# Full attention of a language-model tower: sums packed into one PSUM bank, a third bank for maxima, and splits dealt out anew

**Trace summary.** The page is one execution under the profiler, slowest core; times in us unless marked ns, Lnnn a source line. Parts: engine busy times, 40 slices in busy tenths (PEclk is TensorE's granted clock), DMA queues, the critical chain, the costliest instruction groups (busy, mean ns, idle before and its releaser), DMA issues.

```text
span 2880.1 us, 46537 instructions
## 1 busy us (share of the span) xinstructions
PE 2116.3 (73%) x11683; PEld 1200.4 (42%) x11683; DVE 1914.1 (66%) x3877; ACT 1129.3 (39%) x1904; POOL 1243.1 (43%) x1372
## 2 busy tenths in 40 slices
PE   2559967489777699999996529935599999336762
PEld 1447734367534323333331329922244444135551
DVE  3935463745445588888885724438699999678782
ACT  1325533235533145555554114412144444314551
POOL 5300020300111278888886562445355554637144
PEclk9879968789888699999998669957699999667995
DMA  3555320745302611121113323214322222512342
GB/s 82 205 148 120 84 62 12 271 109 123 99 13 99 212 37 40 40 50 41 40 41 98 120 80 94 85 33 161 99 58 59 52 61 52 131 38 86 104 113 71
DMA packets 224369, 253.58 MB, mean 88 GB/s; under 512 B 31643, under 2 KB 157628, under 8 KB 223739
## 3 DMA queue, kind: packets, MB, share of 16 engines
q1 hardware_dynamic: 215004, 232.95, 28.5%
q0 software_dynamic: 9216, 18.89, 2.5%
HBM read 128.58 MB, written 122.33 MB: 87 GB/s over the span
## 4 chain that ended last, share of the span: by engine, by line
PE 43%; DVE 20%; issue 12%; POOL 8%; DMA 6%; SPq 4%; ACT 3%; DVEq 2%; POOLq 1%; ACTq 1%; PEldq 0%
PE bank L1160 6%; PE bank L1090 6%; PE bank L1154 6%; PE bank L1126 4%; PE bank L1146 3%; PE bank L1859 3%; DVE work L1269 3%; POOL rows_scr L1717 2%; DVE work L467 2%; DMA work<-work 2%; PE bank L1457 2%; POOL work L659 2%; PE bank L1464 2%; SPq L950 2%; POOL work L1726 2%
## 5 line engine op out<-in xcount | busy, mean ns | idle before, releaser
L1222 ACT ACTIVATE work<-bank 128x1024 f32<-128x1024 f32 (+2 forms) x704 | 522.8, 743 | 645.1 <-PE bank L1126 342.8
L1269 DVE TENSOR_REDUCE work<-bank 128x1 f32<-128x512 f32 (+1 forms) x896 | 530.6, 627 | 83.0 <-PE bank L1090 62.6
L921 POOL TENSOR_TENSOR r_work<-work 128x1024 fp32r<-128x1024 f32 (+4 forms) x256 | 425.1, 1660 | 239.2 <-ACT work L1222 238.8
L1090 PE MATMUL bank<-work 96*128 96x512 bf16 (+1 forms) x896 | 335.1, 377 | 57.1 <-DMA work<-v_scr 45.0
L921 DVE TENSOR_TENSOR r_work<-work 128x1024 fp32r<-128x1024 f32 (+3 forms) x256 | 297.7, 1163 | 21.2 <-ACT work L1222 19.8
L1160 PE MATMUL bank<-r_work,vr_all 128*64 128x512 f32 (+1 forms) x896 | 297.2, 402 | 0.0
L1154 PE MATMUL bank<-work 128*64 128x512 bf16 (+1 forms) x896 | 276.5, 378 | 27.7 <-ACT work L1235 22.7
L1126 PE MATMUL bank<-work 99*128 99x512 bf16 (+1 forms) x896 | 269.6, 362 | 0.5 <-ACT work L1222 0.5
L1266 DVE TENSOR_REDUCE work<-bank 96x4 f32<-96x512 f32 x192 | 131.7, 687 | 152.6 <-PE bank L1085 147.0
L1726 POOL DMA_INDIRECT work<-made_scr,work x128 | 128.2, 1002 | 224.7 <-DMA made_scr<-work 157.7
L659 POOL TENSOR_TENSOR work<-work 128x352 bf16<-128x352 f32 (+2 forms) x80 | 90.7, 1134 | 267.9 <-DVE work L786 267.9
(11 more groups left out here) (259 smaller groups left out, 4280.0 us busy)
## 6 DMA issues: line engine op xcount, KB each, us to landing
z_scr<-work SPq DMA_DIRECT2D x384, 64.0 KB, 2.0
work<-z_scr SPq DMA_DIRECT2D x96, 256.0 KB, 4.0
work<-k_stack SPq DMA_DIRECT2D x32, 444.0 KB
work<-q_stack SPq DMA_DIRECT2D x32, 432.0 KB
work<-rows_scr SPq DMA_DIRECT2D x108, 128.0 KB, 2.4
made_scr<-work SPq DMA_DIRECT2D x108, 128.0 KB
work<-q_stack SPq DMA_DIRECT2D x64, 192.0 KB
work<-k_stack SPq DMA_DIRECT2D x64, 192.0 KB
```

Of the source, the lines that this page charges most:

```text
L921: eng.tensor_tensor(R["rest"][t % 4][:, lo:T], R["p"][t % 4][:, lo:T], R["high"][t % 4][:, lo:T], ALU.subtract).then_inc(S[name], 1)
L1090: last = pe.matmul(o[:, 0:w], R["q"][0:sr, j, t * P:(t + 1) * P], R["k"][0:sr, j, k0:k0 + w], start=True, stop=True)
L1222: act.activation(o, x, ACT.Exp, scale=SCALE).then_inc(S["exp"], 1)
L1269: ins = v.tensor_reduce(R["mh"][:, j % 4, t, k0 // CH:k0 // CH + 1], o[:, 0:w], AX_X, ALU.max)
```

**Timings so far.**

| what | value |
|---|---|
| time, median of 3 runs | 2878.65 us |
| profiled execution: its own time, its span | 2881.81 us, 2880.1 us |
| TensorE busy over the span | 2116.3 us (73%) |
| VectorE busy | 1914.1 us (66%) |
| GpSimd busy | 1243.1 us (43%) |
| ScalarE busy | 1129.3 us (39%) |
| stretch 1400 to 1500 us, inside the full attention: TensorE, VectorE, ScalarE, GpSimd busy | 98.95, 88.92, 54.39, 82.87 us |
| granted TensorE clock in that stretch | 1.00 |
| rows of the chain that ended last by engine | TensorE 43%, VectorE 20%, issue 12%, GpSimd 8% |

**Computes.**

```
q, k, v = (xyz[0], xyz[1], xyz[2])
scores = jnp.einsum('bhqc,bhkc->bhqk', q * scale, k)
attn = jax.nn.softmax(scores, axis=-1)
z = jnp.einsum('bhqk,bhkc->bhqc', attn, v).transpose(0, 2, 1, 3).reshape(b, l, c)
z = z @ w_end + b_end
return input_x + z
```

**Modification.** In the full attention alone, the weights of the value products become 128 columns wide: the 64 columns of values and ones stand between two blocks of 64 zero columns. The first half of the queries takes values and zeros, the second zeros and values, and all add into one bank of 128 partitions. The bank that this leaves becomes a third one for the maxima. One copy of 128x512 takes the sums out, and one store writes them. GpSimd makes the rests of steps 1, 2, 4, 5 and 7, VectorE those of 0, 3 and 6. In the splits of maxima and values ScalarE makes the casts and GpSimd the subtractions; GpSimd also fills the zero blocks before the first item.

```diff
-REST_FULL = "vpvpvpvp"
+REST_FULL = "vppvppvp"
...
+            def split_rest(i, j):
+                rest, part = split_parts(R, g, j)
+                pool.wait_ge(S["chain"], at(3 * (first(g, l) + g["slots"] * i + j) + 1))
+                settled(pool)
+                pool.tensor_tensor(rest, rest, part[0], ALU.subtract).then_inc(S["chain"], 1)
...
             def body(i, j, ahead, more):
+                i1, j1 = i + (j + 1) // g["slots"], (j + 1) % g["slots"]
+                i2, j2 = i + (j + 2) // g["slots"], (j + 2) % g["slots"]
                 for t in range(g["steps"]):
+                    if more and t == 1 and g["late"]:
+                        split_rest(i1, j1)
                     if g["rest"][t] == "p":
                         make_rest(pool, S, l, g, i, j, t)
                     if more and t == 1 and g["late"]:
-                        split(i + (j + 1) // g["slots"], (j + 1) % g["slots"])
-                    if ahead and t == (0 if g["mode"] == "window" else 5):
-                        values(i + (j + 2) // g["slots"], (j + 2) % g["slots"])
+                        split_last(i1, j1)
...
+                    if ahead and g["mode"] != "window" and t == 5:
+                        value_rest(i2, j2)
+                    if ahead and g["mode"] != "window" and t == 7:
+                        value_last(i2, j2)
...
+                constant(R["vr"][:, :, :, 2 * HD:3 * HD], 0.0)
+                constant(R["vr"][:, :, :, 3 * HD:], 1.0)
+                for wide in (R["vb_wide"], R["vr_wide"]):
+                    constant(wide[:, :, :, 0:Z_ROWS], 0.0)
+                    constant(wide[:, :, :, 2 * Z_ROWS:], 0.0)
...
+                def sums(half, c0):
+                    if g["packed"]:
+                        return bank[:, 7, :], slice((1 - half) * Z_ROWS, (3 - half) * Z_ROWS)
+                    return bank[0:Z_ROWS, 6 + half, c0 - half * CH:CH], slice(0, Z_ROWS)
...
-                    pe.matmul(bank[0:Z_ROWS, 6 + half, c0 - half * CH:CH], R["vb"][:, j % 4, t, :],
-                              R["high"][t % 4][:, c0:c1], start=(t == 0), stop=(g["mode"] == "causal"),
-                              skip_group_check=True)
+                    o, columns = sums(half, c0)
+                    pe.matmul(o, R["vb_wide"][:, j % 4, t, columns],
+                              R["high"][t % 4][:, c0:c1], start=(t == 0 and (half == 0 or not g["packed"])),
+                              stop=(g["mode"] == "causal"), skip_group_check=True)
...
-                    ins = act.activation(z, bank[0:Z_ROWS, 6:8, :].rearrange("p a b -> p (a b)"), ACT.Copy)
+                    ins = act.activation(R["z"][:, j % 2, :], bank[:, 7, :], ACT.Copy)
...
             def body(i, j, ahead, more):
                 for t in range(g["steps"]):
                     if more or t + g["ahead"] < g["steps"]:
                         exp(*following(i, j, t, g["ahead"], g["steps"], g["slots"]))
                     if g["mode"] == "window" or t == g["steps"] - 1:
                         sums(i, j, t)
+                    if more and t == 0 and g["late"]:
+                        split_high(i1, j1)
+                    if more and t == 1 and g["late"]:
+                        split_middle(i1, j1)
+                    if ahead and t == 4 and g["mode"] != "window":
+                        value_high(i2, j2)
+                    if ahead and t == 6 and g["mode"] != "window":
+                        value_parts(i2, j2)
```

More of the change, by code:

```diff
@@ L105, in geometries @@
         g["rest"] = {"window": "nnn", "full": REST_FULL, "causal": REST_CAUSAL}[mode]
-        g["z_parts"] = (0, 3) if mode == "window" else (0, 1, 2, 3)
+        g["packed"] = mode == "full"
+        g["z_parts"] = (0, 3) if mode == "window" else (0,) if g["packed"] else (0, 1, 2, 3)
         g["ahead"] = 1 if mode == "window" else 3
@@ L111, in geometries @@
         g["late"], g["turn"] = mode == "full", {"window": 1, "full": 0, "causal": 6}[mode]
-        g["fills"] = 2 if mode == "window" else 1
+        g["fills"] = 2 if mode == "window" else 7 if g["packed"] else 1
         g["ones"] = 2 if mode == "window" else 1
@@ L178, in build @@
         v_scr = scratch("v_scr", (B, H, P, 12 * HD))
+        z_packed = scratch("z_packed", (U, P, CH))
         z_scr = [scratch(f"z_scr{x}", (U, HD, T)) for x in range(4)]
@@ L837, in attn_buffers @@
             else:
-                r["vb"] = take([SLOTS, g["nt"], Z_ROWS], BF16)
-                r["vr"] = vr_all
+                r["vb_wide"] = take([SLOTS, g["nt"], 3 * Z_ROWS if g["packed"] else Z_ROWS], BF16)
+                r["vr_wide"] = r_work[:, 4 * T:4 * T + SLOTS * g["nt"] * 3 * Z_ROWS].rearrange(
+                    "p (s t c) -> p s t c", s=SLOTS, t=g["nt"]) if g["packed"] else vr_all
+                middle = slice(Z_ROWS, 2 * Z_ROWS) if g["packed"] else slice(0, Z_ROWS)
+                r["vb"], r["vr"] = r["vb_wide"][:, :, :, middle], r["vr_wide"][:, :, :, middle]
                 r["vt"] = take([g["nt"], HD])
@@ L848, in attn_buffers @@
             r["ap"] = take([SLOTS, 3, P], BF16)
-            r["z"] = take([2, 4 * g["qt"] * g["steps"] if g["mode"] == "window" else T])
+            r["z"] = take([2, 4 * g["qt"] * g["steps"] if g["mode"] == "window" else CH if g["packed"] else T])
             return r
@@ L886, in rows_in, with max_bank, value_links, split_parts @@
             return at(3 * nth(g, l, i, j, 4), 16)
+        def max_bank(g, j, s):
+            return (0, 1, 6)[s % 3] if g["packed"] else (j * (len(max_steps(g)) + 1) + s) % 2
+        def value_links(g, i, j):
+            return 5 * (g["slots"] * i + j + (g["before"]["calls"] - LAYERS) * U)
+        def split_parts(R, g, j):
+            parts = [R["ap"][0:g["nt"], j % 4, x, 0:g["qt"]] for x in range(3)]
+            return R["a"][0:g["nt"], j % 4, 0:g["qt"]], parts
         def step_no(g, l, i, j, t):
@@ L955, in store @@
                 sp.wait_ge(S["oev"], at(g["before"]["oev"] + (l * U + u + 1) * g["evacs"]))
+                if g["packed"]:
+                    sp.dma_start(z_packed[bass.ds(u, 1), :, :].rearrange("u p t -> (u p) t"), R["z"][:, j % 2, :]
+                                 ).then_inc(s, 16)
+                    return
                 for x in g["z_parts"]:
@@ L1001, in values @@
             def values(i, j, fresh=False):
-                u = first(g, l) + g["slots"] * i + j
                 pool.wait_ge(load_sem(S, g, j), loads_in(g, l, i))
                 settled(pool)
[L1007 to L1020, removed]
-                    settled(pool)
[L1023 to L1035, removed]
-                settled(pool)
[L1037 to L1048, removed]
+                if not fresh:
+                    pool.wait_ge(S["pv"], at(step_no(g, l, i, j, 0) - 3 * g["steps"]))
+                    settled(pool)
@@ new lines, in values, with value_rest, value_last @@
+                pool.tensor_copy(R["vf"][:, j % 4, :, 0:HD], R["vc"][:, j, :, :]).then_inc(S["vpad"], 1)
+            def value_rest(i, j):
+                pool.wait_ge(S["vchain"], at(value_links(g, i, j) + 1))
+                pool.wait_ge(S["vpad"], at(first(g, l) + g["slots"] * i + j))
+                settled(pool)
+                pool.tensor_tensor(R["vt"], R["vc"][:, j, :, :], R["vb"][:, j % 4, :, 0:HD], ALU.subtract
+                                   ).then_inc(S["vchain"], 1)
+            def value_last(i, j):
+                pool.wait_ge(S["vchain"], at(value_links(g, i, j) + 5))
+                settled(pool)
+                vb = R["vb"][:, j % 4, :, :]
+                pool.tensor_tensor(vb[:, :, 2 * HD:3 * HD], R["vt"], vb[:, :, HD:2 * HD], ALU.subtract
+                                   ).then_inc(S["vpad"], 1)
@@ new lines, in split_rest, with split_last @@
+            def split_rest(i, j):
+                rest, part = split_parts(R, g, j)
+                pool.wait_ge(S["chain"], at(3 * (first(g, l) + g["slots"] * i + j) + 1))
+                settled(pool)
+                pool.tensor_tensor(rest, rest, part[0], ALU.subtract).then_inc(S["chain"], 1)
+            def split_last(i, j):
+                rest, part = split_parts(R, g, j)
+                pool.wait_ge(S["chain"], at(3 * (first(g, l) + g["slots"] * i + j) + 3))
+                settled(pool)
@@ L1055, in body, with constant @@
                     if more and t == 1 and g["late"]:
-                        split(i + (j + 1) // g["slots"], (j + 1) % g["slots"])
-                    if ahead and t == (0 if g["mode"] == "window" else 5):
-                        values(i + (j + 2) // g["slots"], (j + 2) % g["slots"])
-            values(0, 0, True)
-            values(0, 1, True)
+                        split_last(i1, j1)
+                    if ahead and g["mode"] == "window" and t == 0:
+                        values(i2, j2)
+                    if ahead and g["mode"] != "window" and t == 5:
+                        value_rest(i2, j2)
```

(87 more changed lines are left out.)

**Effect.** New time over old: 1.0737, so slower.

The changed kernel took 3089.72 us (3084.68 to 3096.5), the kernel before 2879.45 us beside it: a ratio of 1.0737, with an interval of 1.0723 to 1.0751. It is slower by 210 us, far above the range of 2845 to 2922.

What follows compares the result with a forecast made beforehand. TensorE was taken to bound full attention; shorter steps, worth some 85 us, were outweighed by waits for GpSimd's late rests: about 0.5 us more an item, 15 us in all. Likeliest 2894 us, range 2845 to 2922.

Steps and rivals of the forecast that it cites:

- The late rests: Full attention: behind the split, GpSimd ends the rests of steps 1 and 2 at 5.85 and 8.15 us; TensorE wants them at about 3.1 and 4.9.
- TensorE bounds the stage, and wide weights shorten its steps: Full attention: value pairs fall to 0.43 us, a step from 2.06 to about 1.72; alone worth some 85 us over 32 items.
- GpSimd's rest of step 1 starts 2.85 us after the turn of the maxima: Exponential of step 3 ends 2.0 us after the turn; cast, hand-offs and subtraction add about 0.85 us, an estimate.
- The rest of step 1 then takes 1.1 us longer because VectorE makes a rest beside it: GpSimd's rest takes 1.89 us plus about 1.1 beside VectorE's rest of 1.22, so it ends at 5.85 us.
- From the end of step 2, five steps at full pace follow: TensorE ends step 2 at 8.6 us; five steps of 1.72 lead to 17.2, with the turn 17.35.
- The fills at the start cost a few microseconds: GpSimd's fills of the zero blocks ahead of the first item were to cost a few microseconds.
- The single store gives a little back: The single store of the sums, with their shorter copy, was to give a little time back.

Runs made afterwards that it cites:

- the packing alone: Changed kernel with both splits whole on GpSimd and only odd steps' rests there, as before; packed sums, third bank, wide weights, single store kept: 2888.92 us, 1.0034 of before.

**Why the prediction was right in its direction and wrong in its size.**

The forecast was 2894 us, slower by 15; measured were 3089.72, slower by 210.

**Main cause.** In GpSimd's program the two small subtractions that split an item's maxima into bfloat16 parts were put ahead of and behind the low part ("rest") of step 1, so ahead of that of step 2. The first waits for ScalarE. GpSimd so falls behind and then works through four long subtractions and a short one without a pause, and VectorE's own rest, begun inside that run, takes 8.12 us instead of 1.22. The maxima of a later item stand behind that rest on VectorE, so TensorE stands still for 3.99 us an item and then runs at half its clock for a while. With nothing moved but these two subtractions, to behind the rest of step 2, the kernel took 2839.73 us: 250 us less than the change, and 1.25% less than the kernel before (0.9858 to 0.9893).

**Two parts of it.** A pause of 0.23 us in GpSimd behind the rest of step 2, with the order left as it was, let VectorE in and brought 2918.18 us (one run); a wait of GpSimd for VectorE's rest, 2932.41. In both VectorE's rest still took 4.43 us. So the starvation, with what follows from it, is worth at least some 157 to 172 us. With the rest of step 1 alone put ahead of the two small subtractions, no rest of VectorE was long, and still the kernel took 2920.58 us, since TensorE waited 1.80 us an item for the rest of step 2. The late rests are the second part: some 80 us lie between 2920.58 and 2839.73. Over 32 items the waits of 1.80 us make 58 of them (an estimate); the granted clock was 0.97 to 0.98 in the one run and 1.00 in the other.

**The direction was not luck.** The late rests that the forecast reckoned with are real: with the rest of step 1 put first, where no rest of VectorE was long but that of step 2 came late, the kernel took 2920.58 us, slower than before and inside the range of 2845 to 2922. What the forecast lacked is the starvation.

Point by point:

- *TensorE bounds the stage, and wide weights shorten its steps.* Right in kind, a little short in size: 2.06 us became 1.81, not 1.72; the two value pairs take 0.46 and 0.47 us, not 0.43. That this gain would be there for the taking was not right: with the packing alone the kernel was 1.0034 of before (1.0018 to 1.0049), and there TensorE waited 1.83 us for VectorE at the turn of the maxima. VectorE was busy or waiting 94.4 us of 100, and the granted clock was 0.97. With the fifth rest on GpSimd, the casts on ScalarE and the split moved behind the rest of step 2 an item took 15.3 us; what each of the three gives was not told apart.
- *GpSimd's rest of step 1 starts 2.85 us after the turn of the maxima (TensorE's transposition of them, once an item).* Right: 1511.19 against 1508.34 is 2.85.
- *The rest of step 1 then takes 1.1 us longer because VectorE makes a rest beside it.* This is the step that failed. The conflict was seen and charged to the wrong engine. GpSimd was not slowed at all (1.88 us, its end at 4.73 us after the turn instead of 5.85), and VectorE paid 6.9 us. The forecast said that such pairs slow each other in the trace of before. There GpSimd alone had paid: VectorE's rest took 1.22 us, and the subtraction that GpSimd began 0.28 us after it took 2.69.

```profile
...
1500.57 1.22 DVE L921 TENSOR_TENSOR r_work<-work 128x1024 fp32r<-128x1024 f32 x1
1500.85 2.69 POOL L921 TENSOR_TENSOR r_work<-work 128x1024 fp32r<-128x1024 f32 x1 [0.60 <-ACT work L1222]
...
```

- *From the end of step 2, five steps at full pace follow.* It fell with the step before it. TensorE came to the end of step 2 sooner than forecast (7.75 us after the turn, not 8.6), but from there to the next turn it took 16.1 us instead of 8.75: the maxima stand behind VectorE's rest, and TensorE waited 3.99 us for them. After that wait its pairs took 0.85 us where they take 0.46, the lower of the two clock levels (1024 columns in 0.85 us are 1.2 GHz); the 4.9 us of this stretch hold 2.5 us of work at full clock, so another 2.4 us an item. The forecast had no term for the clock. Wait, clock and the late rests (1.35 and 0.16) are 7.9 of the 8.5 us by which an item of the change (23.84) exceeds one with the split moved (15.3).
- *The fills at the start cost a few microseconds.* Not to be seen: the first sums came at 1031.3 us against 1035.0 before, and in the six other kernels with such fills between 1028.7 and 1034.7. That scatter is as large as the cost that was forecast.
- *The single store gives a little back.* Not seen: what the store saves was not measured by itself, and 6 us were lost between the stage and the causal attention. ScalarE's wait for the loads of the sums grew from 25.2 to 35.7 us, by the waits before

```profile
...
ACT work L1381 <- DMA work<-z_scr: 25.2, 8, 6.0
...
```

and after:

```profile
...
ACT work L1483 <- DMA work<-z_packed: 35.7, 8, 7.1
...
```

The tables of DMA in the stretch behind the stage have 40 columns in time (busy tenths of the DMA engines, and GB/s). Before, the loads of the sums came in bursts of up to 402 GB/s:

```profile
...
DMA  0005507988999994000795597398488600000000
GB/s 0 0 0 96 102 0 263 308 223 288 352 396 371 396 402 156 12 0 0 254 340 195 159 332 274 82 278 295 176 237 289 255 0 0 0 0 0 0 0 0
...
```

After, the loads of the packed sums keep the engines about half busy, at about 200 GB/s:

```profile
...
DMA  0030245555555555555555555555555510000000
GB/s 0 0 139 30 32 178 192 197 202 198 197 200 192 197 197 198 200 198 200 198 198 198 200 198 198 198 200 200 198 197 202 192 70 0 0 0 0 0 0 0
...
```

The Trainium skill's "DMA: Bandwidth & Descriptors", section "Rules for kernel authors", states that the slowest dimension of a transfer sets how many engines take part; here that is now 8 heads where it was 128 merged rows, and the half share agrees. No run changed that layout, so this cause is argued and not shown.

The Trainium skill's "SBUF — State Buffer", section "Who interferes with whom", states that a VectorE instruction with two inputs in SBUF (the core's on-chip memory) contends with a GpSimd instruction that reads SBUF, and: "Issue order, not op shape, decides who blocks." The traces agree that the one that began later pays, and not both by half: GpSimd in the trace of before (2.69 us, with VectorE at 1.22), VectorE after the change (8.12 us, with GpSimd at 1.88). In one thing they do not fit: in the changed kernel four subtractions of GpSimd that began after VectorE's (1513.04 to 1519.0) went ahead of it. That does not always happen. With the packing alone, VectorE's rest was served between two subtractions of GpSimd that are listed without a pause, after 2.29 us in all. What decides it is open.

**What to carry to other kernels.**

Before work is moved to GpSimd, ask whether it will run without a pause while VectorE needs a subtraction of its own with both operands in SBUF. Here such a run kept VectorE waiting, and a pause of 0.23 us was worth about 170 us. On an engine that works in order, put what waits for another engine behind what is ready and wanted soon: here moving two subtractions of 0.42 us was worth 250 us. And a conflict between two engines is not yet a number: read in the rows who started first, and price both outcomes.

**What the runs showed of the hardware that was not expected.**

- VectorE's subtraction of 128x1024 lasted 8.12 us behind what was left of four long GpSimd subtractions and a short one, 4.43 us behind what was left of two long ones and a short one, and 1.22 us alone. The row spans the wait as well, so that VectorE looks 88% busy in a stretch in which it was starved. With the packing alone it lasted 2.29 us and was served between two GpSimd subtractions listed without a pause.
- A pause of 0.23 us in GpSimd let VectorE's subtraction through; GpSimd's next pair then took 4.46 us instead of 3.75.
- After TensorE had stood still for about 4 us its pairs of 512 columns took 0.85 us instead of 0.43 to 0.46 for some 5 us, and the granted clock of the stretch was 0.86; with the pause in GpSimd it was 1.00.
- Value products with 128 weight columns took 0.46 (bfloat16) and 0.47 us (fp32) a pair where those with 64 columns had taken 0.57 and 0.61.
